# Four slots for gathered rows in the last phase of a graph network kernel, two in the relational phases

### What is the reference?

```python
out_deg = jnp.clip(zeros(n).at[src].add(ones), 1.0, None)
in_deg = jnp.clip(zeros(n).at[dst].add(ones), 1.0, None)
x = features * (out_deg ** (-0.5))[:, None]
agg = jnp.zeros_like(features).at[dst].add(x[src])
return agg * (in_deg ** (-0.5))[:, None]

# around it
h = jnp.maximum(_layernorm(x, axis=-1), 0.0)
x = x + _L0_gnn_ref(...)    # edge weights from an MLP: phase l0
...                         # l1: tensor product; l2a, l2b: two relational convolutions
x = x + _L3_gnn_ref(h, src, dst)   # phase l3
```

### What was edited?

The tile of gathered rows that l2a, l2b and l3 share grows from two slots to four. Phase l3 alone uses all four: a gather there waits for the rows of four chunks ago. For this, all engines' loops in l3 take four chunks at a pass (`fours`), with four chunks written out ahead and, but for GpSimd, four behind. The three phases share four semaphores for landed rows, with counts that go on from phase to phase. The row numbers keep two slots, and their load in l3 waits, as before, until the gather of two chunks ago has landed.

```diff
+class Slot(int):
+    def __new__(cls, four, quad):
+        self = int.__new__(cls, four % 2)
+        self.four, self.quad = four, quad
+        return self
+    def two_ago(self):
+        return Slot((self.four + 2) % 4, self.quad if self.four >= 2 else self.quad - 1)
...
-        rows2 = sb("gathered2", [ROWS, 2, T, F])
+        rows2 = sb("gathered2", [ROWS, 4, T, F])
...
+        FOUR_SLOTS = ("l3",)
+        AFTER_L1 = ("l2a", "l2b", "l3")
+        rows_in_four = [sem(f"rows_in{q}") for q in range(4)]
...
-                "rows_in": [sem(f"{ph}_rows_in{s}") for s in range(2)],
+                "rows_in": rows_in_four if ph in AFTER_L1 else [sem(f"{ph}_rows_in{s}") for s in range(2)],
...
+        def rows_in_by(ph, pair, s):
+            if ph not in AFTER_L1:
+                return 16 * far(ph, s) * (pair + 1)
+            of_two = 16 * PAIRS * sum(far(k, s) for k in AFTER_L1[:AFTER_L1.index(ph)] if k not in FOUR_SLOTS)
+            if ph not in FOUR_SLOTS:
+                return of_two + 16 * far(ph, s) * (pair + 1)
+            return (of_two if s.four < 2 else 0) + 16 * far(ph, s) * (s.quad + 1)
...
+        def fours(eng, body, first, end, tail):
+            for chunk in range(4 * first):
+                body(chunk, chunk // 2, Slot(chunk % 4, chunk // 4))
+            with eng.Fori(first, end) as quad:
+                for j in range(4):
+                    body(4 * quad + j, 2 * quad + j // 2, Slot(j, quad))
+            for chunk in range(CHUNKS - tail, CHUNKS):
+                body(chunk, chunk // 2, Slot(chunk % 4, chunk // 4))
...
-        def near_chunks(eng, body, first=2):
+        def near_chunks(eng, body, ph="l1", first=2):
+            if ph in FOUR_SLOTS:
+                fours(eng, body, 1, QUADS - 1, 4)
+                return
...
                 if later(chunk, 2):
-                    sp.wait_ge(S[ph]["rows_in"][s], 16 * far(ph, s) * pair)
+                    if ph in FOUR_SLOTS:
+                        sp.wait_ge(S[ph]["rows_in"][s.two_ago().four], rows_in_by(ph, pair, s.two_ago()))
+                    else:
+                        sp.wait_ge(S[ph]["rows_in"][s], rows_in_by(ph, pair - 1, s))
...
-                    if later(chunk, 2):
-                        pool.wait_ge(S[ph]["step"], done(ph, ROWS_READ[ph], chunk - 2))
+                    ahead = 4 if ph in FOUR_SLOTS else 2
+                    if later(chunk, ahead):
+                        pool.wait_ge(S[ph]["step"], done(ph, ROWS_READ[ph], chunk - ahead))
...
-                            out=gathered[ph][:, s, t, :], in_=table[ph], out_offset=None,
+                            out=gathered[ph][:, rows_slot(ph, s), t, :], in_=table[ph], out_offset=None,
...
-                        ).then_inc(S[ph]["rows_in"][s], 16)
-                all_chunks(pool, body)
+                        ).then_inc(S[ph]["rows_in"][rows_slot(ph, s)], 16)
+                if ph in FOUR_SLOTS:
+                    fours(pool, body, 1, QUADS, 0)
+                else:
+                    all_chunks(pool, body)
...
-                act.copy(gathered2[:, s, far("l3", s):T, :], ...)
+                act.copy(gathered2[:, four, far("l3", s):T, :], ...)
...
-                dve.wait_ge(S["l3"]["rows_in"][s], 16 * far("l3", s) * (pair + 1))
+                dve.wait_ge(S["l3"]["rows_in"][s.four], rows_in_by("l3", pair, s))
...
-                split(st, gathered2[:, s], lambda k: hot(*((2, 3), (4, 5), (6, 7), ())[k]))
+                split(st, gathered2[:, s.four], lambda k: hot(*((2, 3), (4, 5), (6, 7), ())[k]))
```

More of the change, by code:

```diff
@@ L22 @@
 PAIRS = CHUNKS // 2
+QUADS = CHUNKS // 4
 NEAR_OF = {"l0": (0, 0), "l1": (3, 3), "l2a": (4, 4), "l2b": (4, 4), "l3": (4, 4)}
@@ L248, in build, with rows_slot @@
         S = {}
+        FOUR_SLOTS = ("l3",)
+        AFTER_L1 = ("l2a", "l2b", "l3")
+        rows_in_four = [sem(f"rows_in{q}") for q in range(4)]
         for ph in PHASES:
             S[ph] = {
-                "rows_in": [sem(f"{ph}_rows_in{s}") for s in range(2)],
+                "rows_in": rows_in_four if ph in AFTER_L1 else [sem(f"{ph}_rows_in{s}") for s in range(2)],
                 "step": sem(f"{ph}_vector_step"),
             }
+        def rows_slot(ph, s):
+            return s.four if ph in FOUR_SLOTS else s
+        def rows_in_by(ph, pair, s):
[5 more added lines that the diff above has]
+            return (of_two if s.four < 2 else 0) + 16 * far(ph, s) * (s.quad + 1)
         fields_in = [sem(f"fields_in{s}") for s in range(2)]
@@ L532, in body @@
                                      turned_d[:, chunk - 2:chunk - 1, :].to_broadcast([LO, F, HI])).then_inc(ev("turned_rows_in"), 16)
-                near_chunks(sp, body, 2 + F if ph == "l1" else 2)
+                near_chunks(sp, body, ph, 2 + F if ph == "l1" else 2)
             def stream_l0():
@@ L889, in body @@
                         near_messages(ph, chunk + 2, s)
-                near_chunks(pe, body)
+                near_chunks(pe, body, ph)
             sum_near("l1")
@@ L1076, in near_bits_of, with near_place @@
                 act.copy(near_bits_now[:, s, 0:NEAR_OF[ph][s]].bitcast(I8), bits.bitcast(I8)).then_inc(near_bits_in, 1)
-            def near_place(chunk, s):
+            def near_place(chunk, four):
+                s = four % 2
                 act.wait_ge(near_picked, chunks_before("l3") + chunk + 1)
-                act.copy(gathered2[:, s, far("l3", s):T, :], near_rows_ps["l3"][s][:, 0:NEAR_OF["l3"][s], 0, :]).then_inc(ev("l3_near_placed"), 1)
+                act.copy(gathered2[:, four, far("l3", s):T, :], near_rows_ps["l3"][s][:, 0:NEAR_OF["l3"][s], 0, :]).then_inc(ev("l3_near_placed"), 1)
             def masks_and_near(ph):
@@ L1099, in body @@
                     if later(chunk, 1) and follows(chunk, 1):
-                        near_result(chunk + 1, 1 - s)
+                        near_result(chunk + 1, (s.four + 1) % 4 if ph == "l3" else 1 - s)
                     if ph == "l1":
@@ L1108, in body @@
                         near_bits_of(ph, chunk + 3, 1 - s)
-                near_chunks(act, body)
+                near_chunks(act, body, ph)
             def preload(column, function):
@@ L1469, in body @@
                         near_finish(ph, chunk + 2, pair + 1, s, follows(chunk, 3))
-                near_chunks(dve, body)
+                near_chunks(dve, body, ph)
             dve.wait_ge(added, before("l0") + CHUNKS)
@@ L1618, in l2 @@
                                       edge_norm[:, bass.ds(chunk * T + n, T - n)][:, :, None].to_broadcast([EP, T - n, F]), ALU.mult)
-                    dve.wait_ge(S[ph]["rows_in"][s], 16 * n * (pair + 1))
+                    dve.wait_ge(S[ph]["rows_in"][s], rows_in_by(ph, pair, s))
                     st.mark(dve.tensor_tensor(msg[:, s, 0:n, :], gathered2[:, s, 0:n, :],
```

### Where does the old version spend its time?

How to read it: one execution, slowest core, us unless ns; L and a number is a source line. 1 busy time by engine, 2 the same in 40 slices (tenths; PEclk the granted TensorE clock), 3 DMA queues, 4 the chain that set the end, 5 groups by cost and what they waited for, 6 DMA issues and landing times.

```text
span 4500.1 us, 107824 instructions
## 1 busy us (share of the span) xinstructions
PE 4356.4 (97%) x30591; PEld 3250.0 (72%) x30591; DVE 4096.3 (91%) x11848; ACT 3221.3 (72%) x5358; POOL 3273.1 (73%) x2516
## 2 busy tenths in 40 slices
PE   7999999999998999999999999999999998999998
PEld 5777777777775777777767777777777776666666
DVE  7999999999997999999979999997999998888888
ACT  5777777777774777777757777776777776677777
POOL 6788888888883777777747766765767675777776
PEclk8999999999999999999999999999999999999999
DMA  2111111111112322222211111111111111111111
GB/s 59 28 17 18 18 17 18 17 18 17 18 17 56 84 61 61 61 61 62 61 42 27 28 27 27 28 25 41 28 26 28 27 27 24 31 30 30 30 30 26
DMA packets 339795, 152.11 MB, mean 34 GB/s; under 512 B 250726, under 2 KB 325394, under 8 KB 339754
## 3 DMA queue, kind: packets, MB, share of 16 engines
q0 software_dynamic: 104000, 59.31, 10.3%
q1 hardware_dynamic: 235754, 92.30, 8.2%
HBM read 138.66 MB, written 10.00 MB: 33 GB/s over the span
## 4 chain that ended last, share of the span: by engine, by line
PE 87%; DVE 6%; issue 4%; ACT 1%; DMA 1%; DVEq 0%; another core or an unknown queue 0%; POOL 0%; SPq 0%; POOLq 0%; ACTq 0%
PE acc L664 40%; PE rows_ps L832 17%; PE rows_ps L759 8%; PE bank L759 6%; PE bank L848 5%; PE rows_ps L671 3%; PE eaT_ps L840 3%; PE rows_ps L747 2%; PE rows_ps L668 1%; PE eaT_ps L735 1%; DVE stationary L1325 1%; DVE raw L1349 1%; DVE one_hot L1297 1%; DVE rows_ps L1415 1%; ACT stack L1010 0%
## 5 line engine op out<-in xcount | busy, mean ns | idle before, releaser
L664 PE MATMUL acc<-one_hot,stationary 125*128 125x392 bf16 x12000 | 2334.9, 329 | 51.3 <-DVE stationary L1325 28.4
L648 POOL DMA_INDIRECT gathered<-table_l,row_numbers x1200 | 1598.6, 1332 | 449.8 <-issue 336.9
L664 PEld LDWEIGHTS acc<-one_hot,stationary 125*128 125x128 bf16 x12000 | 1150.8, 99 | 726.0 <-DVE stationary L1325 40.4
L951 ACT ACTIVATE distances<-count_hi,fields 125x392 bf16<-125x392 f16 (+1 forms) x2500 | 1223.1, 558 | 0.0
L1325 DVE TENSOR_TENSOR stationary<-mask,parts 125x1024 bf16<-125x1024 bf16 x1500 | 943.7, 683 | 0.0
L936 ACT CAST mask<-is_lo 125x1024 bf16<-125x1024 f32 x500 | 521.8, 1044 | 485.1 <-issue 293.3
L648 POOL DMA_INDIRECT fields_all<-table_l,row_numbers x500 | 645.8, 1292 | 257.4 <-issue 123.8
L1297 DVE TENSOR_SCALAR one_hot<-count_hi,fields 125x392 bf16<-125x392 f16 x2300 | 738.3, 343 | 13.6 <-issue 13.5
L1415 DVE COPY_PREDICATED rows_ps<-near_bits_now,rows_ps 125x320 f32<-125x320 int8 (+3 forms) x1600 | 580.7, 363 | 181.6 <-PE rows_ps L832 126.7
L648 POOL DMA_INDIRECT gathered<-table_l2a,row_numbers x400 | 511.5, 1279 | 263.3 <-DVE parts L1307 118.8
L648 POOL DMA_INDIRECT gathered<-table_l2b,row_numbers x400 | 511.2, 1278 | 241.3 <-DVE parts L1307 119.3
(11 more groups left out here) (220 smaller groups left out, 4704.0 us busy)
## 6 DMA issues: line engine op xcount, KB each, us to landing
near_key<-near_keys_by_chunk SPq DMA_DIRECT2D x300, 122.1 KB
gathered<-table_l,row_numbers POOLq DMA_INDIRECT x1200
fields<-edge_fields SPq DMA_DIRECT2D x500, 31.2 KB
near_key<-near_keys_by_chunk SPq DMA_DIRECT2D x100, 91.6 KB
fields_all<-table_l,row_numbers POOLq DMA_INDIRECT x500
gathered<-table_l2a,row_numbers POOLq DMA_INDIRECT x400
gathered<-table_l2b,row_numbers POOLq DMA_INDIRECT x400
ea<-in_edge_attr SPq DMA_DIRECT2D x100, 62.5 KB
```

Of the source, the lines that this page charges most:

```text
L648: pool.indirect_dma_start(out=gathered[ph][:, s, t, :], in_=table[ph], out_offset=None, in_offset=bass.IndirectOffsetOnAxis(ap=row_numbers ...
L664: mm = pe.matmul(acc[:, :], stationary[:, s, k, t, :, :].rearrange("p a b -> p (a b)"), one_hot[:, s, t, :], start=first and t == 0 and k ...
L951: ins = act.activation(distances[:, i * n:(i + 1) * n], count_hi[:, 0:n], ACT.Abs, scale=-1.0, bias=fields[:, s, k, t:t + 1].bitcast(F32))
```

### How long did it take before?

| what | value |
|---|---|
| time, median of 3 runs | 4507.49 us (4498.54 to 4508.41) |
| the profiled execution's own time | 4501.9 us |
| its span in the profile | 4500.1 us |
| PE busy | 4356.4 us (97%) |
| DVE busy | 4096.3 us (91%) |
| ACT busy | 3221.3 us (72%) |
| POOL busy | 3273.1 us (73%) |
| within l3, 3800 to 4450 us: PE, DVE, ACT, POOL busy | 595.33, 559.24, 475.36, 484.38 us |

### What was expected?

The prediction took TensorE to set the pace in the last phase. TensorE's branches (8 us), VectorE's (2 to 3 us) and the slots (0 to 2 us) summed to about 10.5 us off 4507.5 us: 4497 us, between 4480 and 4511 us.

### What happened to the run time?

Change in run time: -0.22%.

The changed kernel takes 4494.86 us, median of 20 runs, against 4505.07 us for the kernel before, median of 20 runs beside it: a ratio of 0.9978, with a 95% interval of 0.9971 to 0.9984, some 10 us. A second comparison (six runs against eleven) gave 0.9967 (0.9955 to 0.9979).

The account below looks back on a forecast made before the run.

Parts of the forecast that it names:

- TensorE's branches: TensorE's loop in l3: 24 fewer branches at 0.335 us each, seen as holes before its sums, save 8 us.
- VectorE's branches: VectorE's loop in l3: 24 fewer branches at 0.29 us are 7 us, partly hidden; 2 to 3 us counted.
- Four slots: Gathered rows in l3: GpSimd's waits for VectorE's release go, but no one waits for the rows; 0 to 2 us.
- The strongest way to the other side: In l3, freed gathers lengthen VectorE's stretch to the stationary by 0.2 us in 100 chunks: 20 us lost, about 4517 us.

### Why the prediction came out, and which of its steps did not

The kernel was expected to get about 10.5 us faster by two side terms of a loop that takes four chunks at a pass instead of two, 8 us for TensorE's branches and 2 to 3 us for VectorE's, and 0 to 2 us for the two additional slots. It got 10 us faster (ratio 0.9978, 0.9971 to 0.9984; a second comparison gave 0.9967, 0.9955 to 0.9979). The sum was right, its terms were not: one too large and two too small met in it, and that is luck.

*Main cause.* The taken branches saved on VectorE and TensorE, above all VectorE's. With all else of the change in place, a taken branch put back behind every second chunk on these two engines brought the kernel to 1.0003 (0.9994 to 1.0012) of the kernel before, against 0.9967 to 0.9978 without it; the last phase took 682.2 us with it, 671.4 and 674.7 us without it, and 686.2 us before. The slots are needed beside them for the whole gain: with loops of four and gathers that wait for the rows of two chunks ago the ratio was 0.9992 in both of two comparisons (0.9982 to 1.0002 and 0.9983 to 1.0001).

*TensorE's branches, 24 at 0.335 us, 8 us: this step failed.* The price was taken from a wait named "issue" ahead of the sums, 13.4 us in 40 holes, which was read as TensorE's own branch. The trace of the kernel before shows another wait: each of the 40 holes, as each of the 27 that are named for VectorE's stationary, ended 0.06 us after VectorE was done with the stationary. The hole of 0.53 us is an example: the stationary was done at 4118.56 us, the sum began at 4118.62. With TensorE's loop alone at four chunks the last phase lost 4.1 us, and 88 chunks in its middle 2.1 us, which is near the 3.3 and 2.2 us by which two executions of the changed kernel differ, and the ratio of 0.9996 (0.9987 to 1.0005) does not tell it from nothing. The row "issue" fell to 9.6 us with TensorE's loop changed alone, but to 5.6 us with VectorE's changed alone.

*VectorE's branches, 2 to 3 us of 7 us: mis-sized the other way.* With VectorE's loop alone at four chunks the phase lost 6.5 us, and 88 chunks 5.6 us, most of the 7 us (ratio 0.9991, 0.9982 to 1.0000). VectorE stands between the near rows and the stationary that the next sums need, so its holes of 0.29 us delay TensorE. Before, each of the 45 holes of VectorE had one of TensorE 4.16 to 4.29 us behind it, 0.16 to 0.97 us long, some 27 us of the 36.5 us that TensorE waited ahead of its sums. After, there are 22 such pairs, some 17 us of 24.9 us. In the stretches shown, four chunks have one such pair instead of two, and take 25.70 us instead of 26.42 us. The Trainium skill, page "Advanced Engine Details and Errata", section "Control Flow Timing", gives about 108 ns to a compare-and-branch; the trace shows 0.29 us of idle VectorE at a branch of this loop that is taken, the counting of the loop included, and 0.17 us added by one that isn't, and the measurement decides.

*Four slots, 0 to 2 us, since no one waits for what the gathers fetch: too small.* That was true at the pace before, where VectorE waited once for gathered rows in this phase, 1.2 us at its last chunk. A gather with its issue takes GpSimd (493.9 + 100.2) / 377 = 1.58 us in the changed kernel, four of them 6.3 us, and a chunk took 6.58 us before and 6.42 to 6.45 us after. With VectorE's loop faster and two slots, the rows came late: VectorE waited 14.0 us in the phase with its loop changed alone, 5.4 to 6.2 us with TensorE's loop changed too; with four slots 0 and 1.2 us. By the last phase of the profiled executions the slots are worth about 4 us: 675.0, 678.0 and 678.2 us with loops of four and two chunks of lead, 671.4 and 674.7 us with four (675.0 us with a branch added that isn't taken); and with the old number of branches 682.2 us with four slots, 686.2 us with two. Loops are worth about 9 us by the same executions (686.2 to 677.1, and 682.2 to 673.0 us, means).

*What stays open* is the share of the slots. By the timed ratios loops of four alone gave 0.9992 twice (0.9982 to 1.0002), slots with branches 1.0003, and both together 0.9967 to 0.9978, so that the two would be worth more together than the sum. By the phase they add up. The intervals are 3 to 5 us wide to either side, single executions of the phase differ by 3.3 us, and the runs don't decide between the two readings. The changed kernel was also not timed in the same comparison as loops of four alone or the taken branch; each ratio is against the kernel before in its own comparison. Open too is what the slots could give with the old number of branches, the 4.0 us from 686.2 to 682.2 us, since there was hardly a wait for rows to remove: it may be the difference of two executions.

*The strongest way to the other side, freed gathers that lengthen VectorE's work and cost 20 us: it did not come.* VectorE's first cast of the parts did grow, from 265 to 376 ns, but its work as a whole did not: in 88 chunks VectorE was busy for 511.0 us before, and for 513.9 and 510.4 us in two executions of the changed kernel. TensorE's waits ahead of its sums fell, from 36.5 to 24.9 us. What lengthens the cast is not shown. It was as long (385 ns) with loops of four and a gather that waits for the rows of two chunks ago, but there GpSimd had to wait for VectorE only twice (3.8 us), against 22 times (30.2 us) before, so this does not clear the gathers.

### What carries over to other kernels?

Price a loop's branch on the engine whose result the busiest one waits for next, not on the busiest engine alone; doubling the chunks of a pass there alone gave 5.6 us in 88 chunks, where it gave 8.9 us on both engines. A hole named "issue" says that no releaser was found, not that the engine itself caused it: look when the operand that the instruction reads was done, and whether another engine has a hole at a fixed distance ahead. A wait that isn't there at the old pace can appear at the new one, so extra slots that bring nothing to the time by themselves (1.0003 with the old number of branches) can still be needed beside another change.

### What did the runs show of the hardware?

An inner loop that runs once lengthened VectorE's hole by 0.17 us a pass and cost the kernel no time that can be measured (0.9969 beside 0.9967), while an inner loop of two empty passes on TensorE and VectorE took the whole gain back (1.0003). Loops with twice the instructions added four packets of instructions in the whole execution: 45 in the profile after, 41 before.
